# A graph convolution with gathers: another order of first loads, scaling and clearing, and pair data loaded one pair ahead

**Trace summary.** The page is one execution under the profiler, slowest core; times in us unless marked ns, Lnnn a source line. Parts: engine busy times, 40 slices in busy tenths (PEclk is TensorE's granted clock), DMA queues, the critical chain, the costliest instruction groups (busy, mean ns, idle before and its releaser), DMA issues.

```text
span 1120.6 us, 32321 instructions
## 1 busy us (share of the span) xinstructions
PE 885.8 (79%) x10130; PEld 551.7 (49%) x10130; DVE 744.3 (66%) x1975; ACT 134.8 (12%) x296; POOL 803.0 (72%) x844
## 2 busy tenths in 40 slices
PE   4778877788778877788877888788887878778894
PEld 4445444455444544445444454444544444445594
DVE  7566666667666676666766667666676666766574
ACT  2211011110111101110011110111101110111122
POOL 6477777777777777777777777777777777777423
PEclk9899899998998999988999888998999999998997
DMA  5543333433333333333333333333333343433402
GB/s 139 142 100 85 100 92 93 100 85 100 92 93 100 85 100 90 95 100 85 100 91 94 100 85 100 89 95 100 84 101 89 95 100 83 102 88 97 118 1 72
DMA packets 108989, 105.23 MB, mean 94 GB/s; under 512 B 57270, under 2 KB 87520, under 8 KB 108980
## 3 DMA queue, kind: packets, MB, share of 16 engines
q0 software_dynamic: 38880, 66.14, 24.4%
q1 hardware_dynamic: 66708, 36.92, 12.4%
q10 hardware_dynamic: 3392, 2.06, 0.6%
HBM read 100.99 MB, written 4.05 MB: 94 GB/s over the span
## 4 chain that ended last, share of the span: by engine, by line
POOL 38%; issue 37%; DMA 11%; PE 5%; DVE 4%; POOLq 4%; DVEq 0%; SPq 0%; ACT 0%; ACTq 0%
POOL arena L378 37%; DMA arena<-h_table,index 9%; PE bank L833 3%; DMA index<-src_dram 2%; DVE arena L566 2%; POOLq L246 2%; DVE weights L464 1%; POOL arena L266 1%; POOLq L371 1%; POOLq L386 1%; DVE arena L557 0%; PE bank L766 0%; PE bank L723 0%; PE bank L725 0%; POOLq L363 0%
## 5 line engine op out<-in xcount | busy, mean ns | idle before, releaser
L378 POOL DMA_INDIRECT arena<-h_table,index x812 | 768.4, 946 | 267.3 <-issue 237.3
L766 PE MATMUL bank<-arena,selector 128*32 128x160 f32 (+2 forms) x6496 | 378.6, 337 | 180.5 <-DVE arena L566 179.1
L766 PEld LDWEIGHTS bank<-arena,selector 128*32 128x32 f32 x6496 | 232.9, 111 | 279.0 <-DVE arena L566 253.1
L557 DVE TENSOR_TENSOR arena<-bank,arena 128x256 f32<-128x256 f32 x464 | 181.1, 390 | 257.6 <-DMA arena<-h_table,index 242.5
L566 DVE TENSOR_TENSOR arena<-bank,arena 128x288 f32<-128x288 f32 x812 | 334.3, 447 | 0.0
L746 PE MATMUL bank<-weights,hidden 64*128 64x224 f32 x1632 | 236.2, 406 | 0.0
L746 PEld LDWEIGHTS bank<-weights,hidden 64*128 64x128 f32 x1632 | 149.3, 203 | 132.3 <-issue 91.7
L736 PE MATMUL bank<-edges,weights 128*128 128x512 f32 x236 | 149.0, 719 | 24.3 <-DMA edges<-edges_dram 22.6
L416 ACT ACTIVATE hidden<-bank 128x512 f32<-128x512 f32 x118 | 64.2, 544 | 672.2 <-PE bank L736 672.2
L596 DVE TENSOR_TENSOR selector<-arena,attr 128x1024 f32<-128x1024 f32 x116 | 126.8, 1093 | 24.8 <-DVE arena L583 18.7
L583 DVE TENSOR_TENSOR arena<-iota,rel 128x256 f32<-128x256 f32 x116 | 44.7, 386 | 56.6 <-issue 56.6
(11 more groups left out here) (62 smaller groups left out, 223.7 us busy)
## 6 DMA issues: line engine op xcount, KB each, us to landing
edges<-edges_dram SPq DMA_DIRECT2D x59, 256.0 KB, 2.8
arena<-h_table,index POOLq DMA_INDIRECT x812, 3.0
edges<-edges_dram SPq DMA_DIRECT2D x59, 192.0 KB
index<-src_dram SPq DMA_DIRECT2D x174, 2.0 KB
attr<-attr_dram SPq DMA_DIRECT2D x59, 28.0 KB
arena<-x_dram SPq DMA_DIRECT2D x1, 1120.0 KB, 5.8
index<-src_dram SPq DMA_DIRECT2D x58, 1.0 KB
h_table<-arena ACTq DMA_DIRECT2D x1, 880.0 KB, 4.2
```

The source lines that it names most:

```text
L378: pool.indirect_dma_start(out=gathered[0:rows, j, :], out_offset=None, in_=table, in_offset=bass.IndirectOffsetOnAxis(ap=index[g // 2][0:r ...
L557: nc.vector.tensor_tensor(products[:, g, 0:n, AT_ES:].rearrange("p t (a c) -> p t a c", a=2)[:, :, :, 0:S_CH], wv[:, :, 0:2 * S_CH].rearra ...
L766: last = nc.tensor.matmul(sums_ps[ab][c * WINDOW:(c + 1) * WINDOW, to:to + count * length], selector[:, j * P + c * WINDOW:j * P + (c + 1) ...
```

**Starting point.**

| | before |
|---|---|
| median of 3 runs | 1123.5 us (1123.46 to 1123.64) |
| the profiled execution, its time | 1122.58 us |
| its span in the profile | 1120.6 us |
| PE busy | 885.8 us (79%) |
| POOL (GpSimd) busy | 803.0 us (72%) |
| DVE (VectorE) busy | 744.3 us (66%) |
| ACT (ScalarE) busy | 134.8 us (12%) |
| granted TensorE clock, mean | 0.934 |
| DMA, mean over the span | 94 GB/s |

**Reference program.**

```python
h_s = s @ lin1_ws * a / sqrt(64)                 # 64 scalar channels
h_v = einsum('nci,cd->ndi', v, lin1_wv) * a / sqrt(32)   # 32 vector channels x 3
w = silu(edge_scalars @ fc_w1 / 8) @ fc_w2 / 8   # 224 weights per edge
es, ev = h_s[edge_src], h_v[edge_src]            # gather of rows by source
mid = products of w, es, ev and edge_attr        # 5 kinds of message
agg = segment_sum(mid, edge_dst) / 4             # sum by destination
out = gated(x @ sc + agg @ lin2)
return layernorm(x + out)
```

**Patch.** SyncE's first loads are put in another order, and dst_units and dst_tiles are issued by ScalarE's queue. All scaling of weights and of the two diagonals moves from VectorE to ScalarE (ScalarE issues the diagonals before tile 12 of the table, the output weights after the first two SiLUs). VectorE clears acc_c in two parts, where GpSimd cleared it whole; GpSimd still clears acc_k. The first pair's edges and indices and the first pair's attributes are asked for at the start; in the loop SyncE asks for the following pair's, with one zero pair after the last. Attributes go two pairs ahead. dst_units is padded from 116 to 128 partitions. The matmul that turns the diagonals moves from tile 12 to tile 16. The functions are those of the kernel above; `load_edges` and `load_index` hold the two DMA calls that stood in the loop.

```diff
 @block.sync
             load_weights(0)
-            load_x(0)
-            load_x(1)
-            sp.dma_start(dst_units[:, :], dst_units_d).then_inc(s_dstu, 16)
-            load_x(2)
-            load_x(3)
+            for k in range(len(X_SPLIT) - 1):
+                load_x(k)
             load_weights(1)
-            sp.dma_start(dst_tiles[:, :], dst_tiles_d).then_inc(s_dstt, 16)
+            for half in range(len(HALVES)):
+                load_edges(half, 0)
+            for q in range(len(INDEX_COLS)):
+                load_index(q, 0)
+            sp.dma_start(attr[:, 0:PAIR_ATTR], attr_d[:, 0:PAIR_ATTR]).then_inc(s_attr, 16)
             load_weights(2)
-            sp.dma_start(attr[:, 0:PAIR_ATTR], attr_d[:, 0:PAIR_ATTR]).then_inc(s_attr, 16)
+            sp.wait_ge(s_attr, 16)
+            sp.dma_start(attr[:, PAIR_ATTR:2 * PAIR_ATTR], attr_d[:, PAIR_ATTR:2 * PAIR_ATTR]).then_inc(s_attr, 16)
             sp.wait_ge(s_ctl, 1)
...
-                sp.reg_mov(reg, 0)
+                sp.reg_mov(reg, 1)
                 with sp.Fori(0, pairs) as v:
                     n = passes_of(sp, v)
-                    with sp.Fori(0, n):
-                        it = counted(sp, reg)
-                        for half, (a, b) in enumerate(HALVES):
+                    with sp.Fori(0, n) as j:
+                        it = sp.snap(reg, min_val=1, max_val=pairs * max_passes)
+                        sp.reg_alu(next_pair, v + (j + 1) // n, pairs, ALU.min)
+                        following = sp.snap(next_pair, min_val=0, max_val=pairs)
+                        for half in range(len(HALVES)):
                             sp.wait_ge(s_hid_mm, it * 2 + (half + 1))
-                            sp.dma_start(edges[:, a:b],
-                                         edges_d[bass.ds(v, 1), :, a:b].rearrange("a p n -> (a p) n"))\
-                              .then_inc(s_edges[half], 16)
-                        for q, (a, b) in enumerate(INDEX_COLS):
+                            load_edges(half, following)
+                        for q in range(len(INDEX_COLS)):
                             sp.wait_ge(s_prod, it * NG + 2 * (q + 1))
-                            sp.dma_start(index[q][:, :],
-                                         src_d[bass.ds(v, 1), :, a:b].rearrange("a p n -> (a p) n"))\
-                              .then_inc(s_index[q], 16)
+                            load_index(q, following)
                         sp.reg_add(reg, reg, 1)
-                    c = bass.ds((v + 1) * PAIR_ATTR, PAIR_ATTR)
-                    sp.wait_ge(s_attr, v * 16 + 16)
+                    c = bass.ds((v + 2) * PAIR_ATTR, PAIR_ATTR)
+                    sp.wait_ge(s_attr, v * 16 + 32)
                     sp.dma_start(attr[:, c], attr_d[:, c]).then_inc(s_attr, 16)
-                it = counted(sp, reg)
-                for half, (a, b) in enumerate(HALVES):
-                    sp.wait_ge(s_hid_mm, it * 2 + (half + 1))
-                    sp.dma_start(edges[:, a:b], edges_d[pairs - 1, :, a:b]).then_inc(s_edges[half], 16)
 @block.gpsimd
             pool.memset(acc_k[:, NN:], 0.0).then_inc(s_zeroed, 1)
-            pool.memset(acc_c[:, :], 0.0).then_inc(s_zeroed, 1)
 @block.scalar
             act.dma_start(node_attr[:, :], node_d).then_inc(s_nodes, 16)
+            act.dma_start(dst_units[:, :], dst_units_d).then_inc(s_dstu, 16)
+            act.dma_start(dst_tiles[:, :], dst_tiles_d).then_inc(s_dstt, 16)
+            def scale(rows, col, n, by):
+                w = w_of(rows, col, n)
+                return nc.scalar.activation(w, w, ACT.Copy, scale=by)
+            act.wait_ge(s_weights[0], 16)
+            scale((0, S_CH), C_PA, P, 1 / math.sqrt(S_CH))
+            scale((S_CH, P), C_PA, P, 1 / math.sqrt(V_CH))
+            scale((0, V_CH), C_PB, P, 1 / math.sqrt(V_CH)).then_inc(s_lin1, 1)
             for i in range(node_tiles):
+                if i == DIAGONALS_AT:
+                    act.wait_ge(s_const, 3)
+                    act.wait_ge(s_spans, 1)
+                    eye = ident[0:n_units, 0:n_units]
+                    nc.scalar.activation(diag[:, 0:n_units], eye, ACT.Copy, scale=lo[0:n_units, 0:1])
+                    nc.scalar.activation(diag[:, n_units:], eye, ACT.Copy, scale=passes[0:n_units, 0:1])\
+                      .then_inc(s_diag, 1)
                 act.wait_ge(s_h_mm, i + 1)
...
             silu(0, 0, True)
             silu(0, 1, True)
+            act.wait_ge(s_weights[2], 16)
...
+            scale(high, TERM_AT[6], width(6, 7), c / math.sqrt(96.0)).then_inc(s_out_w, 1)
             act.wait_ge(s_ctl, 1)
 @block.vector
             nc.vector.memset(xb[V_CH:2 * V_CH, :], 0.0).then_inc(s_xb_zero, 1)
-            dve.wait_ge(s_weights[0], 16)
-            scale((0, S_CH), C_PA, P, 1 / math.sqrt(S_CH))
-            scale((S_CH, P), C_PA, P, 1 / math.sqrt(V_CH))
-            scale((0, V_CH), C_PB, P, 1 / math.sqrt(V_CH)).then_inc(s_lin1, 1)
+            for c in range(2):
+                nc.vector.memset(acc_c[:, c * NN:(c + 1) * NN], 0.0).then_inc(s_zeroed, 1)
             dve.wait_ge(s_dstu, 16)
...
-            dve.wait_ge(s_const, 3)
-            eye = ident[0:n_units, 0:n_units]
-            nc.vector.tensor_scalar(diag[:, 0:n_units], eye, lo[:, 0:1], None, ALU.mult)
-            nc.vector.tensor_scalar(diag[:, n_units:], eye, passes[:, 0:1], None, ALU.mult).then_inc(s_diag, 1)
+            dve.sem_inc(s_spans, 1)
             dve.wait_ge(s_rows, 1)
 @block.tensor
-            UNIT_ROWS_AFTER = node_tiles // 2
+            UNIT_ROWS_AFTER = 2 * node_tiles // 3
```

More of the change, by code:

```diff
@@ L98, in build @@
     NN = node_tiles * P
-    n_units = dst_units_d.shape[0]
-    pairs = n_units // 2
+    pairs = src_d.shape[0] - 1
+    n_units = 2 * pairs
+    assert n_units <= P
     last_base = NN - WINDOW
@@ L114, in build @@
     node_attr = sb("node_attr", [P, node_tiles])
-    attr = sb("attr", [P, (pairs + 1) * PAIR_ATTR])
+    attr = sb("attr", [P, (pairs + 2) * PAIR_ATTR])
     rel = sb("rel", [P, pairs * SLOTS])
     dst_tiles = sb("dst_tiles", [P, pairs * SLOTS], I32)
-    dst_units = sb("dst_units", [n_units, UNIT], I32)
+    dst_units = sb("dst_units", [P, UNIT], I32)
     edges = sb("edges", [P, UNIT])
@@ L129, in build @@
     xb = acc_k[:, 0:NN]
[L131 to L135, removed]
+    lo = sb("lo", [P, 1])
+    hi = sb("hi", [P, 1])
+    span = sb("span", [P, 1], I32)
+    span_windows = sb("span_windows", [P, 1], I32)
+    passes = sb("passes", [P, 1])
     diag = sb("diag", [n_units, 2 * n_units])
@@ L208, in build @@
     s_table = sem("table_stored")
+    s_spans = sem("unit_spans_ready")
     s_diag = sem("unit_diagonals_made")
@@ L252, in build @@
     WARM_UP = 8
+    DIAGONALS_AT = node_tiles // 2
     STORE_SPLIT = (0, 9, node_tiles - 8, node_tiles - 4, node_tiles - 1)
@@ L280, in load_x, with load_edges @@
                 sp.dma_start(xb[0:V_CH, a:b], xb_d[:, a:b]).then_inc(s_x[k], 16)
-            load_weights(0)
-            load_x(0)
-            load_x(1)
-            sp.dma_start(dst_units[:, :], dst_units_d).then_inc(s_dstu, 16)
-            load_x(2)
-            load_x(3)
-            load_weights(1)
-            sp.dma_start(dst_tiles[:, :], dst_tiles_d).then_inc(s_dstt, 16)
+            def load_edges(half, pair):
+                a, b = HALVES[half]
+                sp.dma_start(edges[:, a:b], edges_d[bass.ds(pair, 1), :, a:b].rearrange("a p n -> (a p) n"))\
+                  .then_inc(s_edges[half], 16)
@@ new lines, in load_index @@
+            def load_index(q, pair):
+                a, b = INDEX_COLS[q]
+                sp.dma_start(index[q][:, :], src_d[bass.ds(pair, 1), :, a:b].rearrange("a p n -> (a p) n"))\
+                  .then_inc(s_index[q], 16)
+            load_weights(0)
+            for k in range(len(X_SPLIT) - 1):
+                load_x(k)
+            load_weights(1)
+            for half in range(len(HALVES)):
+                load_edges(half, 0)
+            for q in range(len(INDEX_COLS)):
+                load_index(q, 0)
@@ L290, in _ @@
+            sp.dma_start(attr[:, 0:PAIR_ATTR], attr_d[:, 0:PAIR_ATTR]).then_inc(s_attr, 16)
             load_weights(2)
-            sp.dma_start(attr[:, 0:PAIR_ATTR], attr_d[:, 0:PAIR_ATTR]).then_inc(s_attr, 16)
+            sp.wait_ge(s_attr, 16)
+            sp.dma_start(attr[:, PAIR_ATTR:2 * PAIR_ATTR], attr_d[:, PAIR_ATTR:2 * PAIR_ATTR]).then_inc(s_attr, 16)
             sp.wait_ge(s_ctl, 1)
-            with sp.register("sync_iteration") as reg:
-                sp.reg_mov(reg, 0)
+            with sp.register("sync_iteration") as reg, sp.register("following_pair") as next_pair:
+                sp.reg_mov(reg, 1)
@@ L325, in _ @@
-                sp.wait_ge(s_prod, it * NG + NG)
+                it = sp.snap(reg, min_val=1, max_val=pairs * max_passes + 1)
+                sp.wait_ge(s_prod, it * NG)
                 sp.dma_start(y_all[:, 0:Y_FIRST, :], x_d[0:Y_FIRST * P, :].rearrange("(i p) c -> p i c", p=P))\
```

(34 more changed lines are left out.)

**Forecast.** GpSimd's 812 gathers were taken to set the pace, so only the first gather's start counted: 27 instead of 38.38 us, 11.4 earlier. 1123.5 - 11.4 = 1112.1; predicted 1112 us, range 1108.5 to 1116.

**After the run.** Run time went down by 1.0%.

| | before | after |
|---|---|---|
| median of 4 executions | 1123.57 us (1123.46 to 1124.13) | 1112.01 us (1111.59 to 1113.45) |
| the profiled execution, its time | 1122.58 us | 1113.45 us |
| its span | 1120.6 us | 1111.7 us |
| first gather starts | 38.38 us | 25.38 us |
| last gather starts | 1053.04 us | 1044.11 us |

The ratio of after to before is 0.9899, 95% interval 0.9887 to 0.9911: the kernel is 11.6 us faster. Those 8.9 us split so: 13.0 gained before the first gather, 4.1 lost between the first and the last, nothing after.

A forecast was written before the change was run, and what follows sets the result against it.

The forecast's parts named there:

- The gathers on GpSimd set the pace: Loop: 812 GpSimd gathers of 946 ns, about 0.3 us issue between, unshortened by the change; first one's start, 38.38 us, counts.
- the clash of VectorE's scaling with GpSimd's clearing: Before the projection: three VectorE scalings span 14.02 us, ending only after GpSimd's second clearing; on ScalarE, weights ready near 6 us.
- First gather at 27: Start of the gather loop: near 26 instead of 38.4, plus 1 us allowance, gives 27, 11.4 us earlier.
- The sum: Whole kernel: 1123.5 - 11.4 = 1112.1 us, with the gain all from the earlier first gather.
- late x rows: Projection, tile 10: xb of tiles 10 to 16 landed near 17 us, wanted near 12; shares the 1 us allowance.
- ScalarE's wait for the unit spans: Table, tile 12: ScalarE may stand until VectorE makes the spans after two more clearings; shares the 1 us allowance.
- the two late terms: Before the first gather: late loads of x and ScalarE's wait at tile 12, 1 us allowed for both together.
- Loading the next pair's data saves nothing in the loop: Gather loop: already fed a pass ahead, so loading the next pair's data should save nothing there.
- strongest way to slower: Gather loop: register arithmetic before each pass's loads makes indices late; 0.4 us in 58 passes, 23 us, 1135 us; slower 0.03.
- At the end the x rows come 2 to 3 us later and are absorbed: Kernel end: a spare index and attribute load precedes x's first rows; 2 to 3 us later, absorbed because TensorE paces.

**Why the prediction was right.**

The forecast was 1112 us, and the kernel took 1112.01. The mechanism was right, but the exact number is luck with terms that cancel, so here is each step.

**The gathers on GpSimd set the pace, and only the first one's start counts.** Right in the main; the loop between them was not quite untouched, as said below. The span before the first gather shrank by 13.0 us, and the stretch behind the last gather stayed at 67.6 us.

**The main cause is the clash of VectorE's scaling with GpSimd's clearing.** Right. Before, three small multiplications on VectorE spanned 14.02 us because GpSimd was clearing accumulators in SBUF at the time, and TensorE waited for them until 18.50. In the old kernel with nothing changed but that GpSimd's clearings wait for the scaling, the same instructions on VectorE took 0.73 us and the kernel took 1115.7 us instead of 1124.0. In the new kernel with the scaling put back on VectorE alone, they took 8.66 us, until the one clearing left to GpSimd was over, and the kernel took 1120.8 us beside 1124.0 for the old one: 8.4 of the 11.6 us gained were gone.

**First gather at 27.** It came at 25.38. The sum took the weights as ready near 6, with TensorE starting then, and kept the 19.9 us from there to the first gather, which gives 26; one microsecond was then allowed for late x rows and for ScalarE's wait for the unit spans, the reach of the destinations of each unit of edges. TensorE did start at 6.46, but for another reason: the weights were ready at 4.41, and what it then waited for was the first rows of x, which land at 6.3 in the new order and at 4.8 in the old kernel. So this step hit by luck. Neither of the two late terms came, and the stretch shortened to 18.9 us. The x rows of tiles 10 to 16 landed at 11.1, 1.9 us before TensorE reached tile 10 at 12.95, and the spans were ready at about 13.7, before ScalarE reached tile 12 at 14.76. That the loads would be early enough was the least certain step, and the runs show how much hung on it: with the loads of the destination arrays back on SyncE's queue and unpadded, TensorE stood 5.55 us at tile 10, the first gather came at 30.77, and the kernel took 1117.8 us. Taken away one at a time, the scaling part costs 8.4 us and the load part 5.4, more together than the 11.6 gained: neither gives its worth without the other, and the prediction gave the loads too small a place.

**Loading the next pair's data saves nothing in the loop.** Right: with nothing loaded ahead and the rest of the change kept, the kernel took 1110.2 us, no more than with the whole change. But it costs something, which the sum left out. The prediction's strongest way to slower named it: register arithmetic ahead of each pass's loads, at 0.4 us a pass, 23 us in all. The arithmetic is indeed there, and delays the edge loads by 0.26 us in each pass of 14 gathers. It didn't work by making indices late. VectorE's second building of the one-hot selector in a pass starts 0.22 us later, so that it still runs when the tenth gather starts, and that gather is held: 0.07 us a pass, 4.1 us in the profiled execution. In the old kernel with twice this arithmetic added and nothing else, the tenth gather grew from 0.95 to 1.12 us and the kernel took 1131.5 us instead of 1123.9. So the mechanism was right in its cause, wrong in its path, and more than five times too large. By the medians the cost is nearer 1.4 us than 4.1 (13.0 us gained ahead of the first gather, 11.6 in all), if the head is the same in every execution. The new kernel without the arithmetic took 1111.2 us, which the spread of the runs doesn't tell from 1112.0.

**The sum.** The 13.0 us gained ahead of the first gather, where 11.4 were forecast, and a loss of 1.4 to 4.1 in the loop, where none was, nearly cancel: that is why 1112 was met so closely.

**At the end the x rows come 2 to 3 us later and are absorbed.** They came 1.5 us later, and were absorbed.

**What to carry to other kernels.**

When a tiny VectorE instruction has an absurd duration, look at what GpSimd does over exactly that stretch: the work may only need another engine or another order, and one added wait can show it; here that wait alone made the old kernel 8.2 us faster. Once such a block is gone, the next one stands close behind it, here the landing of the inputs, so a change that moves both gains more than either part. Register work added to an engine that mostly waits isn't free if it sits right ahead of a transfer that others time themselves by; compare the means of each place in a loop's pass, which find a loss that the totals spread over everything.

**What was not expected of the hardware.**

- A gather that starts while VectorE builds the selector from two operands in SBUF is held, one that is two thirds done is not: 1.14 us against 0.94 in one pass. The delay grew with the overlap: 0.95, 1.02 and 1.12 us in the mean for a selector that starts 1.01, 0.78 and 0.65 us ahead. Where they overlap by more than 0.15 us, the gather grows by the overlap less 0.13 us.
- A division, a minimum and their register cost SyncE about 0.24 us a pass (edges 6.31 against 6.55 us ahead), enough to matter on an engine that in the kernel after waits 676.7 of 1111.7 us for VectorE's products alone.
- A single VectorE scaling of weights stayed held through two GpSimd clearings that follow each other (13.51 us, from 4.71 until behind 18.13); it wasn't let in between them. VectorE's own clearings of acc_c took 2.73 us beside a GpSimd clearing and without one.
- A standstill of TensorE costs more than its length. With the destination loads back, the engine stood 5.55 us, and its granted clock was then 0.51 for 4.7 us: two matmuls of the projection took 0.43 us where they take 0.22 at 1.00, and the rest of the projection took 2.3 us longer.
- The profile's granted clock doesn't always tell this. In the kernels before and after it reads 1.00, the higher level, from the start of the projection, and yet two matmuls take 0.43 us at first (18.50 to about 23.9 before, 6.46 to about 10.6 after) and 0.22 behind that. The matmuls on constants that come before end at 4.84 us in both.
